# Gated feed-forward stages without a loop, with two PSUM places for the sums and a store by quarters

**Trace summary.** The page is one execution under the profiler, slowest core; times in us unless marked ns, Lnnn a source line. Parts: engine busy times, 40 slices in busy tenths (PEclk is TensorE's granted clock), DMA queues, the critical chain, the costliest instruction groups (busy, mean ns, idle before and its releaser), DMA issues. The chain is left out here.

```text
span 2575.6 us, 40622 instructions
## 1 busy us (share of the span) xinstructions
PE 2164.4 (84%) x13236; PEld 1257.7 (49%) x13236; DVE 1698.3 (66%) x4632; ACT 1339.0 (52%) x2768; POOL 386.8 (15%) x420
## 2 busy tenths in 40 slices
PE   3679999986792987697479999797899999999797
PEld 2423333335691765587343334686533333333687
DVE  4489999926455544555578883656688888884655
ACT  2616777775462332454516666323266667767322
POOL 2220000014424100523220001400200000000300
PEclk7859999998895998899669999898789999999899
DMA  2335123003441001344273430100211100100100
GB/s 84 73 75 145 26 32 46 1 3 88 138 144 60 1 0 30 89 142 135 88 113 44 53 38 3 50 1 10 78 18 18 18 18 18 18 18 2 50 1 33
DMA packets 120616, 128.92 MB, mean 50 GB/s; under 512 B 30552, under 2 KB 99416, under 8 KB 120184
## 3 DMA queue, kind: packets, MB, share of 16 engines
q1 hardware_dynamic: 114280, 109.72, 19.4%
q0 software_dynamic: 6144, 16.79, 2.1%
HBM read 84.77 MB, written 46.14 MB: 51 GB/s over the span
## 5 line engine op out<-in xcount | busy, mean ns | idle before, releaser
L1044 ACT ACTIVATE a_at_PR<-a_at_s 128x512 f32<-128x512 f32 (+3 forms) x896 | 438.8, 555 | 210.5 <-PE a_at_s L956 159.6
L1069 DVE TENSOR_REDUCE a_at_mxp<-a_at_s 128x1 f32<-128x512 f32 x640 | 405.0, 683 | 42.3 <-PE a_at_s L941 40.7
L1044 ACT ACTIVATE b_at_PR<-b_at_s 128x512 f32<-128x512 f32 (+3 forms) x768 | 342.8, 490 | 145.2 <-PE b_at_s L960 99.4
L1066 DVE CUSTOM_DVE_ANT_0 b_at_junk<-b_at_s,b_at_mask 128x128 bf16<-128x128 f32 (+3 forms) x512 | 237.9, 486 | 49.4 <-PE b_at_s L941 35.3
L975 PE MATMUL a_at_o<-a_at_PR,a_at_VS 128*32 128x512 f32 (+3 forms) x1792 | 218.2, 559 | 0.1
L941 PE MATMUL a_at_s<-a_at_K,a_at_Q 99*128 99x512 bf16 (+1 forms) x560 | 203.5, 373 | 6.2 <-DVE a_at_mxp L1066 3.6
L1069 DVE TENSOR_REDUCE b_at_mxp<-b_at_s 128x1 f32<-128x512 f32 x256 | 176.0, 687 | 31.2 <-PE b_at_s L941 28.0
L956 PE MATMUL a_at_s<-a_at_Q,a_at_K 99*128 99x512 bf16 (+3 forms) x560 | 189.0, 358 | 5.3 <-ACT a_at_PR L1044 5.2
L975 PE MATMUL b_at_o<-b_at_PR,b_at_VS 128*32 128x512 f32 (+3 forms) x1536 | 163.6, 498 | 0.1
L941 PE MATMUL b_at_s<-b_at_K,b_at_Q 99*128 99x512 bf16 (+1 forms) x480 | 153.1, 339 | 9.7 <-DVE b_at_mxp L1066 6.2
L941 PE MATMUL a_at_s<-a_K,a_Q 99*128 99x512 bf16 (+1 forms) x336 | 137.0, 427 | 17.8 <-PEq L64 11.1
(11 more groups left out here) (362 smaller groups left out, 5067.6 us busy)
## 6 DMA issues: line engine op xcount, KB each, us to landing
m_xb<-xs SPq DMA_DIRECT2D x92, 128.0 KB, 2.2
ys<-m_ysb SPq DMA_DIRECT2D x92, 128.0 KB, 1.7
a_at_Q<-q SPq DMA_DIRECT2D x60, 128.0 KB
a_at_K<-k SPq DMA_DIRECT2D x60, 128.0 KB
q<-a_p_q SPq DMA_DIRECT2D x48, 128.0 KB, 1.8
k<-a_p_q SPq DMA_DIRECT2D x48, 128.0 KB, 1.8
xs<-in_moe_w SPq DMA_DIRECT2D x8, 720.0 KB
a_Q<-q SPq DMA_DIRECT2D x36, 128.0 KB
```

Source lines behind the costliest of these rows:

```text
L1044: act.activation(PR[:, n % 4, h, q0:CH], s2[:, bank2(q, n, h), q0:CH], ACT.Exp, scale=scale).then_inc(p_ready, 1)
L1066: dve.tensor_tensor_reduce(junk[:, bank, 0:cols], s1[:, bank, 0:cols], mask[:, CH - cols:CH], 1.0, NEG, ALU.add, ALU.max, to).then_inc(s1_ ...
L1069: dve.tensor_reduce(to, s1[:, bank, 0:cols], AX.X, ALU.max).then_inc(s1_free, 1)
```

**Starting point.**

| | before |
|---|---|
| median of 3 runs | 2575.46 us (2575.34 to 2579.39) |
| profiled execution | 2577.39 us |
| its span | 2575.6 us |
| its mean granted TensorE clock | 0.905 |
| TensorE matmul busy | 2164.4 us, 84% |
| VectorE busy | 1698.3 us, 66% |
| ScalarE busy | 1339.0 us, 52% |
| last gated stage, first matmul to last add | 2423.46 to 2566.57 us |

**Computes.**

```python
def _L1_ffn_ref(x, W1, W2, W3):              # hidden width H = 1024
    up_gate = jnp.einsum('bsd,hd->bsh', x, W1)
    up_lin = jnp.einsum('bsd,hd->bsh', x, W3)
    hidden = jax.nn.silu(up_gate) * up_lin
    hidden = fwht(hidden)
    return jnp.einsum('bsh,dh->bsd', hidden, W2)
...
x = x + _L1_attn_a_ref(_layernorm(x, axis=-1), ...)
x = x + _L1_ffn_ref(_layernorm(x, axis=-1), ...)
x = x + _L1_attn_b_ref(_layernorm(x, axis=-1), ...)
x = x + _L1_ffn_ref(_layernorm(x, axis=-1), ...)
```

**Change tried.** The loop of a gated stage is written out as 32 steps, with no drain between the 16th and the 17th. `py` becomes two places, used in turn, so that a down projection waits for the add two before it. Branches that these two stages do not take (a gate, a third tile) are dropped; `pg` shrinks from three to two banks each. The last stage gets `out` and stores each chunk of 512 tokens once its 8 adds are done; the store phase goes.

```diff
-        pg = [ph.psum(f"pg{u}", [P, 3, CH]) for u in range(2)]
-        py = ph.psum("py", [P, TPC, D])
+        pg = [ph.psum(f"pg{u}", [P, 2, CH]) for u in range(2)]
+        py = [ph.psum(f"py{u}", [P, TPC, D]) for u in range(2)]
...
             def _(sp):
                 experts.load(sp, ahead, E)
+                if out is not None:
+                    rows = out.rearrange("b (n p) d -> p (b n) d", p=P)
+                    for c in range(NCH):
+                        sp.wait_ge(y_out, (c + 1) * E)
+                        ts = slice(c * TPC, (c + 1) * TPC)
+                        sp.dma_start(rows[:, ts, :], X[:, ts, :]).then_inc(stored, 16)
+                    sp.wait_ge(stored, 16 * NCH)
...
-                def down(j, k):
-                    n, e = 2 * E * j + k, k % E
-                    pe.wait_ge(lo_ok, nth(n))
-                    pe.wait_ge(y_out, nth(n))
+                def down(n):
+                    e = n % E
+                    pe.wait_ge(lo_ok, n + 1)
+                    if n >= 2:
+                        pe.wait_ge(y_out, n - 1)
...
-                with pe.Fori(0, NCH // 2) as j:
-                    for k in range(2 * E):
-                        hidden(j, k)
-                        if k >= 2:
-                            down(j, k - 2)
-                    down(j, 2 * E - 2)
-                    down(j, 2 * E - 1)
+                for n in range(N):
+                    hidden(n)
+                    if n >= 2:
+                        down(n - 2)
+                down(N - 2)
+                down(N - 1)
...
+                for n in range(N):
+                    dve.wait_ge(sg_ok, n + 1)
+                    if n >= 2:
+                        dve.wait_ge(lo_ok, n - 1)
+                    dve.tensor_tensor(hf[:, n % 2, :], sg[:, n % 2, :], pg[n % 2][:, 1, :], ALU.mult).then_inc(h_ok, 1)
+                    if n >= 2:
+                        add(n - 2)
+                    dve.wait_ge(hi_ok, n + 1)
+                    dve.tensor_tensor(hlo[:, n % RH, :], hf[:, n % 2, :], f(hhi[:, n % RH, :]),
+                                      ALU.subtract).then_inc(lo_ok, 1)
+                add(N - 2)
+                add(N - 1)
...
-def store(nc, X, out):
-    with Phase(nc, "store") as ph:
...
-                sp.dma_start(out.rearrange("b (n p) d -> p (b n) d", p=P), X[:, :, :]).then_inc(stored, 16)
-                sp.wait_ge(stored, 16)
...
-        store(nc, X, out)
```

More of the change, by code:

```diff
@@ L1209, in _, with gated_ffn @@
                 summed(NT - 1)
-def gated_ffn(nc, name, X, xn, ident, experts, rest):
+def gated_ffn(nc, name, X, xn, experts, out=None):
     xhi, xlo = xn
-    E, W1, ahead = experts.w1.shape[0], experts.w1.shape[2], experts.ahead
+    E, ahead = experts.w1.shape[0], experts.ahead
     w1hi, w1lo, w2hi, w2lo = experts.w1hi, experts.w1lo, experts.w2hi, experts.w2lo
[L1221 to L1230, removed]
+    N, RH = NCH * E, 4
     with Phase(nc, name) as ph:
         experts.semaphores(ph)
-        sg = ph.sb("sg", [P, 2, 2, CH])
-        hf = ph.sb("hf", [P, 2, K2, CH])
-        hhi, hlo = ph.sb("hhi", [P, RH, K2, CH], F32R), ph.sb("hlo", [P, RH, K2, CH], F32R)
-        pg = [ph.psum(f"pg{u}", [P, 3, CH]) for u in range(2)]
-        py = ph.psum("py", [P, TPC, D])
[L1238 to L1253, removed]
+        sg, hf = ph.sb("sg", [P, 2, CH]), ph.sb("hf", [P, 2, CH])
+        hhi, hlo = ph.sb("hhi", [P, RH, CH], F32R), ph.sb("hlo", [P, RH, CH], F32R)
+        pg = [ph.psum(f"pg{u}", [P, 2, CH]) for u in range(2)]
+        py = [ph.psum(f"py{u}", [P, TPC, D]) for u in range(2)]
+        g_full, sg_ok, h_ok, hi_ok, lo_ok, y_full, y_out, stored = (
+            ph.sem(n) for n in ("g_full", "sg_ok", "h_ok", "hi_ok", "lo_ok", "y_full", "y_out", "stored"))
         with nc.Block() as block:
@@ L1271, in _, with hidden @@
             def _(pe):
[L1272 to L1287, removed]
-                    n, e = 2 * E * j + k, k % E
[L1289 to L1296, removed]
+                def hidden(n):
+                    c, e = n // E, n % E
+                    at = slice(c * CH, (c + 1) * CH)
+                    if ahead <= n < E:
+                        pe.wait_ge(experts.lo_cut, n - ahead + 1)
+                    if n >= 2:
+                        pe.wait_ge(h_ok, n - 1)
+                    for m in range(2):
+                        cs = slice(m * P, (m + 1) * P)
+                        ins = three_terms(pe, pg[n % 2][:, m, :],
                                           [((w1hi[:, e, q, cs], w1lo[:, e, q, cs]), (xhi[:, q, at], xlo[:, q, at]))
@@ L1299, in hidden @@
                     ins.then_inc(g_full, 1)
-                def down(j, k):
-                    n, e = 2 * E * j + k, k % E
-                    pe.wait_ge(lo_ok, nth(n))
-                    pe.wait_ge(y_out, nth(n))
-                    if rest:
-                        pe.wait_ge(zeroed, zeros)
+                def down(n):
[3 more added lines that the diff above has]
+                        pe.wait_ge(y_out, n - 1)
                     for t in range(TPC):
@@ L1309, in down @@
                         ts = slice(t * P, (t + 1) * P)
[L1310 to L1313, removed]
+                        ins = three_terms(pe, py[n % 2][:, t, :],
+                                          [((hhi[:, n % RH, ts], hlo[:, n % RH, ts]), (w2hi[:, e, 0, :], w2lo[:, e, 0, :]))])
@@ L1314, in down @@
                     ins.then_inc(y_full, 1)
-                pe.sem_inc(y_full, RH)
-                with pe.Fori(0, NCH // 2) as j:
-                    for k in range(2 * E):
-                        hidden(j, k)
-                        if k >= 2:
-                            down(j, k - 2)
-                    down(j, 2 * E - 2)
-                    down(j, 2 * E - 1)
+                for n in range(N):
+                    hidden(n)
+                    if n >= 2:
+                        down(n - 2)
@@ new lines, in _ @@
+                for n in range(N):
+                    act.wait_ge(g_full, n + 1)
+                    if n >= 2:
+                        act.wait_ge(h_ok, n - 1)
+                    act.activation(sg[:, n % 2, :], pg[n % 2][:, 0, :], ACT.Silu).then_inc(sg_ok, 1)
+                    act.wait_ge(h_ok, n + 1)
+                    if n >= RH:
+                        act.wait_ge(y_full, n - RH + 1)
+                    act.activation(hhi[:, n % RH, :], hf[:, n % 2, :], ACT.Copy).then_inc(hi_ok, 1)
@@ L1350, in _ @@
             @block.vector
             def _(dve):
[L1352 to L1370, removed]
-                    dve.wait_ge(gcut, 3)
-                    dve.tensor_tensor(lg[:, :, :], lg[:, :, :], wide(small[:, 1, :]), ALU.mult).then_inc(gcut, 1)
-                    dve.wait_ge(gcut, 4)
-                    for t in range(NT):
-                        ins = dve.max(top[:, t, :], lg[:, t, :])
-                    ins.then_inc(gcut, 1)
-                    dve.wait_ge(gcut, 5)
-                    dve.tensor_tensor(small[:, 0, :], top[:, :, 0], top[:, :, 1], ALU.add).then_inc(gcut, 1)
-                    for t in range(NT):
-                        ins = dve.max_index(topi[:, t, :], top[:, t, :], lg[:, t, :])
-                    ins.then_inc(gcut, 1)
-                    for e in range(EX):
-                        ins = dve.memset(number[:, :, e:e + 1], float(e))
-                    ins.then_inc(gcut, 1)
-                    dve.wait_ge(gcut, 8)
-                    dve.tensor_scalar(small[:, 0, :], small[:, 0, :], 1e-20, None, ALU.add).then_inc(gcut, 1)
-                    dve.tensor_copy(topf[:, :, :], topi[:, :, 0:2]).then_inc(gcut, 1)
-                    dve.wait_ge(gcut, 10)
-                    dve.reciprocal(small[:, 1, :], small[:, 0, :]).then_inc(gcut, 1)
-                    for m in range(2):
-                        dve.tensor_tensor(chosen[:, m, :, :], number[:, :, :], wide(topf[:, :, m]),
-                                          ALU.is_equal).then_inc(gcut, 1)
-                    dve.wait_ge(gcut, 13)
-                    dve.tensor_tensor(chosen[:, 0, :, :], chosen[:, 0, :, :], chosen[:, 1, :, :], ALU.add).then_inc(gcut, 1)
-                    dve.wait_ge(gcut, 14)
-                    dve.tensor_tensor(lg[:, :, :], lg[:, :, :], chosen[:, 0, :, :], ALU.mult).then_inc(gcut, 1)
-                    dve.wait_ge(gcut, 15)
-                    dve.tensor_tensor(cw[:, :, 0:EX], lg[:, :, :], wide(small[:, 1, :]), ALU.mult).then_inc(gcut, 1)
-                    dve.wait_ge(gcut, 16)
@@ L1402, in _ @@
-                if rest:
-                    dve.wait_ge(zeroed, zeros)
-                def add(j, k):
-                    n, e = 2 * E * j + k, k % E
-                    dve.wait_ge(y_full, n + (1 + RH))
-                    if gate_w is None:
-                        tok = bass.ds(2 * TPC * j + TPC * (k // E), TPC)
-                        ins = dve.tensor_tensor(X[:, tok, :], py[:, :, :], X[:, tok, :], ALU.add)
-                    else:
```

(51 more changed lines are left out.)

**Estimate beforehand.** The prediction took the gated stages as bound by TensorE wherever the pipeline is full. Middles 5.6, ends 5.0 and store 4.6 us sum to 15.2 us less, giving 2560.3 us, between 2556 and 2565.

**After the run.** Run time went down by 0.64%.

The changed kernel took 2559.42 us (median of 4 runs, 2558.69 to 2559.90) beside 2575.4 us before (now the median of four runs): 0.9936 of the time, 95% interval 0.9918 to 0.9953. The profiled execution has a span of 2558.1 us in place of 2575.6, 17.5 us less; the one before, 2577.39 us, was 2.0 us above the median of its runs. Total work hardly moved (TensorE busy 2160.5 us beside 2164.4, VectorE 1697.8 beside 1698.3); what went is waiting.

What follows compares the result with a forecast made beforehand.

Steps and rivals of the forecast that it cites:

- The store: After the last add: storing by quarters leaves 4.4 us for the last 512 KB in place of 9.0, 4.6 us less.
- a second place: Gated stages: no gain where the pipeline is full, only where two down projections follow each other; 8 waits, 11.3 us.
- The two middles of the stages: Middle of each gated stage: the drain goes altogether, 4 waits of down projections for adds, about 5.6 us.
- The two ends: End of each gated stage: last down projection waits only for the low half, last add about 2.5 us sooner; twice, 5.0 us.
- The removed set-up of the loop: Gated stages: dropping the loop's set-up may give some tenths of a microsecond more, outside the sum.
- The rival: Gated stages: longer code makes TensorE wait for instructions, 0.5 us in each of 64 steps, 32 us, 2592 us; slower overall: 0.03.

**Why the prediction was right, term by term.**

The prediction was 2560.3 us and 15.2 us less, as a sum of three terms; measured were 2559.42 us and 16.0 us less between the medians, 17.5 us between the two spans. The main cause is that down projections no longer wait for adds: this gave 5.76 us in each of the two gated stages, 11.5 of the 17.5 us. The store gave 5.2 us more. The mechanism was right and every term a little too small: they measured 6.4, 5.1 and 5.2 us, with 1.0 us for the set-up of the loop 17.7 us by the two traces. That the median came within 1 us of the forecast is in part luck: the medians differ by less than the traces, as the traced execution before was 2.0 us above the median of its runs.

- That a second place buys nothing while hidden and down projections alternate, and only counts where two down projections follow each other, was right. With one place put back the written-out kernel lost 2.53 us per stage, all at its end, and the middle stayed free. The stage then took 130.21 us from the first down projection to the last add in place of 127.68.
- The two middles of the stages, where the loop let its last down projections run out before the next pass, were put at 5.6 us, as four waits of 1.41 us. Measured: 3.22 us each, 6.4 us in all. This term was a little too small, since a group of 12 matmuls that starts from standstill also takes 1.67 us in place of the 1.43 us of one in full stream, and the idle time alone does not hold that. The Trainium skill has the reason in "TensorE: Matmul & The Clock Gate", section "Step-by-step: what each phase is for": the end of one matmul overlaps the start of the next only when they follow without a gap. The trace agrees: the matmuls of a group start 0.12 us apart and last 0.28 us, so 0.16 of the 0.24 us is the end of the last one, which nothing overlaps; the rest is the first matmul, at 0.35 us.
- The two ends were put at 5.0 us, from the moment at which the last low half is ready. Measured: 2.53 us each, 5.1 us, with a wait of 0.48 us for the low half as the only one left.
- The store was put at 4.6 us less, with 3.4 us for the last 512 KB and 0.2 us to issue it. Measured: 5.20 us less; the quarter landed after 3.0 us (median of four, and 2.95 for the last), and SyncE issued it 0.03 us after the last add. The third quarter left 28.7 us before the last and not 33 us or more, since the last adds follow each other sooner than in full stream; that cost nothing. With the single store put back the stretch behind the last add was 9.1 us again, and the stage no shorter. "DMA: Bandwidth & Descriptors" of the Trainium skill, section "Anatomy of one DMA", fits a transfer by about 2.0 us plus the bytes at 436 GB/s, for transfers issued in another way; an estimate by it is 3.2 us for the quarter and 6.8 us for the whole. Measured were 3.0 and 7.5.
- The removed set-up of the loop was called some tenths of a microsecond. Measured: the first matmul comes 0.5 us sooner behind the norm in each stage (0.81 in place of 1.31 us), 1.0 us in all. No experiment took the set-up alone away, but both kernels that kept the loop with two places still had 1.3 us there, and those that wrote the steps out 0.8.
- The rival was that the written-out code, twice as long, makes TensorE wait for its instructions, half a microsecond in each step. It did not: with two places and the drain kept, loop and written-out steps agree within 0.03 us from the first down projection on, 128.38 us.

So of the three parts each does its own: writing out alone saves 3.2 us a stage, two places alone 5.1 us (133.44 to 128.38), and both 5.76 us, less than their sum, since both remove the waits in the middle. As for the time of the whole kernel, the two builds that kept the loop with two places came out 4 us slower in an attention stage that none of the edits touch: in each group of heads one maximum of VectorE started 0.33 us late, 15 times, and TensorE waited for it. A transfer of instructions started 0.6 to 0.9 us behind each late one, and in no other kernel so near; that it is the cause is not shown. The stage gains were there, but with the places alone the whole took 2572.65 us against 2578.07 before.

**What to carry to other kernels.**

Look for places where a stage's pipeline drains: the ends of a loop's passes, and of the stage. In this kernel the second accumulation buffer earned its time only there, and writing the steps out removed the drain in the middle, which the buffer only shortened from 3.2 to 0.7 us. A final store that waits for everything can go out in parts behind each finished part: what is left on the path is the time of the last part. And judge an edit by the stretches of the trace that it touches as well as by the total, since here a total hid 4 us from elsewhere.

**What the runs showed of the hardware that was not expected.**

The repeatability of a stretch at constant clock: the two gated stages of seven kernels took 127.68, 128.38, 130.22 or 133.44 us from the first down projection to the last add, each figure within 0.02 us between stages and kernels of one order of work. The runs of the whole kernel before spread over 7 us on one chip (2575.56 to 2582.68), and the start of a stage over 1.5 us (9.7 to 11.1 us to the first down projection).

The attention's score matmuls, with unchanged instructions, took 533.1 to 533.9 us from the first to the last in five of the kernels, the one before and the changed one among them, and 537.5 and 537.9 us in the two that kept the loop with two places. In these two the same instruction of VectorE started 0.33 us late in 15 groups of heads in a row, with its input ready. Each time a transfer of 8 KB of instructions started 0.63 to 0.94 us behind it; in the kernel before, that transfer came 4.0 us behind the same instruction, and the instruction was in time.

A jump back at the end of a loop pass cost TensorE nothing that shows: the next hidden projection began right behind the last down projection (2494.27 us, the end of the 1.69 us that began at 2492.58).
